# Opening experts worked in half-slots, and the routing counts in 16 bits

### What does this kernel compute?

```python
# stage 1: every expert takes the 64 best tokens of each batch
top_p, top_idx = jax.lax.top_k(probs_et, cap)
xin = jnp.take_along_axis(x[:, None, :, :], top_idx[..., None], axis=2)
h = jax.nn.gelu(jnp.einsum('BElC,ECH->BElH', xin, w1), approximate=False)
y = jnp.einsum('BElH,EHC->BElC', h, w2) * top_p[..., None]
out = jnp.zeros((B, T, C), x.dtype).at[b_idx, top_idx].add(y)
...
# stage 2: every token chooses two experts; its slot is its place in a running count
m1 = jax.nn.one_hot(top1, N_EXPERTS, dtype=x.dtype)
m2 = jax.nn.one_hot(top2, N_EXPERTS, dtype=x.dtype)
loc1 = jnp.cumsum(m1, axis=0) - 1.0
loc2 = jnp.cumsum(m2, axis=0) - 1.0 + m1.sum(0, keepdims=True)
...
h = jax.nn.relu(jnp.einsum('ecd,edf->ecf', buf, w1) + b1[:, None, :])
y = (jnp.einsum('ecf,efd->ecd', h, w2) + b2[:, None, :]) * (1.0 - MOE_TOKEN_DROPOUT)
```

### What was edited?

The first expert of each stage is turned and its hidden layer computed in two halves of 256 slots. In stage 1 the matches of experts 2 to 7 are put between those parts, and VectorE finds experts 0 and 1 before it marks the others. In stage 2 `PICK`, `ONES` and a copy of the triangle (`TRI`, made by GpSimd at the start) are in BF16, the column sums come first, and the choice of the gates (`picked(G12, ...)`) is moved behind the row indices. Three ScalarE activations on one column (`WARM`) are added: an Exp at the start, a Gelu ahead of stage 1 and an Exp behind it.

```diff
-        PICK = carve(XINT, 4352, 2, NT, NE)
+        PICK = carve(XINT, 4352, 2, NT, NE, dt=BF16)
...
-        ONES = sb("ONES", [P, P])
+        ONES = sb("ONES", [P, P], BF16)
+        TRI = sb("TRI", [P, P], BF16)
+        WARM = sb("WARM", [P, 1])
...
+            if opening(e):
+                return ht[:, 0, :, 2 * P * half:2 * P * half + 2 * P]
...
# GpSimd
+            nc.gpsimd.tensor_copy(TRI[:, :], tri).then_inc(g_const, 1)
# ScalarE
+            act.wait_ge(s_const, 64)
+            nc.scalar.activation(WARM[:, :], cst("slot"), ACT.Exp)
...
+            nc.scalar.activation(WARM[:, :], cst("token")[:, 0:1], ACT.Gelu)
...
-            turned(0)
-            hidden(0)
+            for half in range(2):
+                turned(0, half)
+                hidden(0, half)
             turned(1)
...
             hidden(NE - 1, 1)
+            nc.scalar.activation(WARM[:, :], cst("slot"), ACT.Exp)
             attention_rounds_12(act, body)
...
-            turned(NE)
-            hidden(NE)
+            for half in range(2):
+                turned(NE, half)
+                hidden(NE, half)
# VectorE
-            mark(0)
-            for e in range(NE):
-                if e + 1 < NE:
-                    mark(e + 1)
-                find(e)
+            for e in range(2):
+                mark(e)
+                find(e)
+            for e in range(2, NE):
+                mark(e)
+            for e in range(2, NE):
+                find(e)
...
-            picked(G12[:, :, :], PICK, PRR.unsqueeze(1).to_broadcast([P, 2, NT, NE]))
-            dve.wait_ge(p_rte, 2)
+            dve.wait_ge(p_rte, 1)
...
+            dve.wait_ge(p_rte, 2)
             s.step(nc.vector.tensor_tensor(LOC, PS[0][:, 0:2 * NE * NT].rearrange("p (k i e) -> p k i e", k=2, i=NT),
...
             nc.vector.scalar_tensor_tensor(DSTI[:, :], EMPTY[:, :], -1.0, IDS[:, :], ALU.add, ALU.add).then_inc(v_map, 1)
 
+            picked(G12[:, :, :], PICK, PRR.unsqueeze(1).to_broadcast([P, 2, NT, NE]))
# TensorE
-            for e in range(NE):
+            def match(e):
+
                 pe.wait_ge(v_mark, e + 1)
                 wait(pe, v_found, e - 3)
...
+            match(0)
+            match(1)
+            turn_inputs(0, 0)
+            hidden(0, 0)
+            match(2)
+            match(3)
+            turn_inputs(0, 1)
+            hidden(0, 1)
+            for e in range(4, NE):
+                match(e)
+            turn_inputs(1)
             pe.wait_ge(v_find, NE)
             pe.wait_ge(v_found, NE)
-            turn_inputs(0)
-            hidden(0)
-            turn_inputs(1)
...
-            mm(PS[0][:, 0:2 * NT * NE], tri, picks, start=True, stop=True).then_inc(p_rte, 1)
+            pe.wait_ge(g_const, 9)
             mm(PS[1][:, 0:2 * NT * NE], ONES[:, :], picks, start=True, stop=True).then_inc(p_rte, 1)
+            mm(PS[0][:, 0:2 * NT * NE], TRI[:, :], picks, start=True, stop=True).then_inc(p_rte, 1)
...
-            turn_inputs(NE)
-            hidden(NE)
+            for half in range(2):
+                turn_inputs(NE, half)
+                hidden(NE, half)
             gates()
             turn_inputs(NE + 1)
```

More of the change, by code:

```diff
@@ L424, in pieces @@
         def pieces():
-            yield from (("t", 0), ("h", 0), ("t", 1))
+            yield from (("t", 0, 0), ("h", 0, 0), ("t", 0, 1), ("h", 0, 1), ("t", 1))
             for e in range(NE - 3):
@@ L434, in pieces @@
             yield from (("h", e + 1, 1), ("h", e + 2, 1), ("o", e + 1, 2), ("o", e + 1, 3), ("o", e + 2, 2), ("o", e + 2, 3))
-            yield from (("t", NE), ("h", NE), ("t", NE + 1))
+            yield from (("t", NE, 0), ("h", NE, 0), ("t", NE, 1), ("h", NE, 1), ("t", NE + 1))
             for e in range(NE, 2 * NE):
@@ L458, in halved, with opening, turned_at @@
             return NE - 2 <= e < NE
-        def turned_at(e):
-            return AT["t", e] + CT
+        def opening(e):
+            return e % NE == 0
+        def turned_at(e, half=1):
+            return (AT["t", e, half] if opening(e) else AT["t", e]) + CT
         def hidden_at(e):
-            return (AT["h", e, 1] if halved(e) else AT["h", e]) + FT
+            return (AT["h", e, 1] if halved(e) or opening(e) else AT["h", e]) + FT
         def out_at(e, st):
@@ L472, in hidden_part @@
         def hidden_part(e, half):
-            return ht[:, e % 2] if half is None else ht[:, half, :, 2 * P * (e % 2):2 * P * (e % 2) + 2 * P]
+            if half is None:
+                return ht[:, e % 2]
+            if opening(e):
+                return ht[:, 0, :, 2 * P * half:2 * P * half + 2 * P]
+            return ht[:, half, :, 2 * P * (e % 2):2 * P * (e % 2) + 2 * P]
         @block.sync
@@ L658, in _ @@
             nc.gpsimd.tensor_tensor(ROWOFF[:, :], cst("token")[:, 0:1], cst("slot"), ALU.subtract).then_inc(g_const, 1)
-            pool.wait_ge(g_const, 7)
+            nc.gpsimd.tensor_copy(TRI[:, :], tri).then_inc(g_const, 1)
+            pool.wait_ge(g_const, 8)
             nc.gpsimd.tensor_scalar(ROWOFF[:, :], ROWOFF[:, :], 4.0, 5.0, ALU.mult, ALU.subtract).then_inc(g_const, 1)
@@ L901, in _, with turned @@
             nc.scalar.copy(part(1), REST).then_inc(a_topk, 1)
-            def turned(e):
+            nc.scalar.activation(WARM[:, :], cst("token")[:, 0:1], ACT.Gelu)
+            def turned(e, half=None):
+                cols = slice(0, SLOT) if half is None else slice(SLOT // 2 * half, SLOT // 2 * half + SLOT // 2)
                 for c in range(CT):
-                    k = AT["t", e] + c
+                    k = AT[("t", e) if half is None else ("t", e, half)] + c
                     act.wait_ge(p_h, k + 1)
-                    src = PTT[k % 4 // 2][:, k % 2, :]
+                    src = PTT[k % 4 // 2][:, k % 2, cols]
                     if e < NE:
-                        ins = nc.scalar.copy(ZT[e % 2][:, c, :], src)
+                        ins = nc.scalar.copy(ZT[e % 2][:, c, cols], src)
                     else:
-                        ins = nc.scalar.activation(ZT[e % 2][:, c, :], src, ACT.Identity,
+                        ins = nc.scalar.activation(ZT[e % 2][:, c, cols], src, ACT.Identity,
                                                    bias=LNP[:, 3, c:c + 1], scale=LNP[:, 2, c:c + 1])
@@ L916, in hidden @@
                 if e >= 2:
-                    act.wait_ge(p_y, out_at(e - 2 if half is None else NE - 4 + half, 3))
-                if e == NE:
+                    act.wait_ge(p_y, out_at(NE - 4 + half if halved(e) and half is not None else e - 2, 3))
+                if e == NE and half == 0:
                     act.wait_ge(s_b1, 16)
@@ L1288, in _ @@
             s.settle()
-            dve.wait_ge(g_const, 8)
+            dve.wait_ge(g_const, 9)
             def mark(e):
@@ L1661, in _, with turn_inputs @@
                 ins.then_inc(p_find, 1)
-            def turn_inputs(e):
+            def turn_inputs(e, half=None):
                 par = e % 2
                 for c in range(CT):
-                    k = AT["t", e] + c
+                    k = AT[("t", e) if half is None else ("t", e, half)] + c
                     wait(pe, a_h, k - 3)
-                    for st in range(ST):
+                    for st in range(ST) if half is None else range(2 * half, 2 * half + 2):
                         if c == 0:
@@ L1677, in hidden @@
                 pe.wait_ge(s_w1[par], 16 * (e // 2 + 1))
-                pe.wait_ge(a_h, turned_at(e))
+                pe.wait_ge(a_h, turned_at(e, half))
                 cols = slice(0, SLOT) if half is None else slice(SLOT // 2 * half, SLOT // 2 * half + SLOT // 2)
@@ L1691, in outputs @@
                 if st == 0 or (halved(e) and st == 2):
-                    pe.wait_ge(a_h, AT[("h", e) if half is None else ("h", e, half)] + FT)
+                    pe.wait_ge(a_h, hidden_at(e) if half is None else AT["h", e, half] + FT)
                     pe.wait_ge(s_w2[par], 16 * (e // 2 + 1))
```

### Where does the old version spend its time?

One profiled execution on the slowest core, in us unless ns is written; L12 is line 12 of the kernel. 1 busy time (PEld: TensorE's weight loads), 2 busy tenths in 40 slices (PEclk: granted clock), 3 DMA queues, 4 the chain that ended last, 5 costly groups with the idle time before them and its releaser, 6 DMA issues.

```text
span 1258.2 us, 18559 instructions
## 1 busy us (share of the span) xinstructions
PE 1091.7 (87%) x6616; PEld 734.5 (58%) x6616; DVE 595.6 (47%) x2176; ACT 415.3 (33%) x576; POOL 404.0 (32%) x352
## 2 busy tenths in 40 slices
PE   3699998837999999979999999889887289999995
PEld 3356565424666688846666666556553146666665
DVE  4677876563000000266777766878775701111111
ACT  2254444312222211324443445544543032222220
POOL 4353433005143444322211223323320141344433
PEclk9699999867999999979999999999988589999998
DMA  6734554422144333462343322345362032434421
GB/s 178 194 90 132 139 138 115 147 63 72 58 153 149 125 126 101 121 160 86 110 113 108 78 77 77 102 123 132 93 177 86 30 96 68 142 126 120 135 80 39
DMA packets 94640, 140.29 MB, mean 111 GB/s; under 512 B 17560, under 2 KB 74719, under 8 KB 94548
## 3 DMA queue, kind: packets, MB, share of 16 engines
q1 hardware_dynamic: 85332, 114.52, 31.8%
q0 software_dynamic: 9216, 24.58, 6.3%
HBM read 103.41 MB, written 35.66 MB: 111 GB/s over the span
## 4 chain that ended last, share of the span: by engine, by line
PE 70%; DVE 13%; issue 6%; ACT 4%; DMA 4%; POOL 1%; SPq 1%; POOLq 0%; DVEq 0%; ACTq 0%
PE PTT L1684 18%; PE PS L1699 8%; PE PO L1536 8%; PE PS L1477 6%; PE PTT L1521 5%; DVE JUNK L1175 4%; PE PS L1500 4%; PE PM L1699 4%; PE PO L1699 4%; PE PS L1485 3%; PE PM L1561 3%; ACT XINT L870 2%; PE PTT L1519 2%; PE PTT L1526 2%; DVE MX L1170 2%
## 5 line engine op out<-in xcount | busy, mean ns | idle before, releaser
L1684 PE MATMUL PTT<-YALL,WREG 128*128 128x512 f32 (+1 forms) x576 | 227.9, 555 | 3.7 <-issue 2.9
L870 ACT ACTIVATE XINT<-PTT 128x1024 f32<-128x1024 f32 x192 | 191.4, 1025 | 109.4 <-PE PTT L1521 74.7
L1500 PE MATMUL PS<-STK 96*128 96x256 bf16 x768 | 144.1, 290 | 47.2 <-DVE MX L1175 28.0
L1684 PEld LDWEIGHTS PTT<-YALL,WREG 128*128 128x128 f32 x576 | 111.1, 194 | 112.0 <-issue 108.2
L649 POOL TENSOR_TENSOR RSTD<-VE,POWH 128x2 f32<-128x2 f32 x48 | 34.4, 716 | 392.2 <-DVE VE L1010 391.9
L1521 PE MATMUL PTT<-STK 99*128 99x256 bf16 (+1 forms) x768 | 142.0, 284 | 20.6 <-ACT XINT L870 15.5
L1500 PEld LDWEIGHTS PS<-STK 96*128 96x128 bf16 x768 | 58.6, 101 | 128.7 <-DVE MX L1175 62.4
L1699 PE MATMUL PS<-WREG,STK 128*128 128x256 f32 x512 | 113.0, 379 | 0.0
L1521 PEld LDWEIGHTS PTT<-STK 99*128 99x128 bf16 (+1 forms) x768 | 74.6, 101 | 59.4 <-ACT XINT L870 26.0
L1175 DVE CUSTOM_DVE_ANT_0 JUNK<-PS,XINT 128x256 bf16<-128x256 f32 x256 | 94.2, 418 | 31.2 <-PE PS L1500 29.5
L1699 PEld LDWEIGHTS PS<-WREG,STK 128*128 128x128 f32 x512 | 97.4, 190 | 18.2 <-issue 5.7
(11 more groups left out here) (195 smaller groups left out, 1613.2 us busy)
## 6 DMA issues: line engine op xcount, KB each, us to landing
WREG<-in_w SPq DMA_DIRECT2D x32, 1024.0 KB, 6.2
query_key_parts<-QKP SPq DMA_DIRECT2D x24, 768.0 KB, 3.7
STK<-query_key_parts SPq DMA_DIRECT2D x96, 192.0 KB, 3.5
STK<-query_key_parts SPq DMA_DIRECT2D x96, 128.0 KB, 3.5
STK<-query_key_parts SPq DMA_DIRECT2D x96, 64.0 KB, 3.8
YALL<-in_ctxT SPq DMA_DIRECT2D x16, 256.0 KB, 3.1
WQKV<-in_wqkv SPq DMA_DIRECT2D x3, 768.0 KB, 5.1
Xall<-in_x SPq DMA_DIRECT2D x8, 256.0 KB, 6.7
```

The lines of the kernel that those rows point to most:

```text
L870: nc.scalar.activation(PT[pr % 4].rearrange("p h a t -> p (h a t)"), PTT[pr % 2][:, :, :].rearrange("p h k -> p (h k)"), ACT.Exp).then_inc ...
L1500: ins = mm(bk[:, h * T:(h + 1) * T], QS[q.par][0:KSTK, 2 * hp + h, a * P:(a + 1) * P], KS[q.par][0:KSTK, 2 * hp + h, :], start=True, stop= ...
L1684: ins = mm(PTT[k % 4 // 2][:, k % 2, 0:cols.stop - cols.start], W1[par][:, c, f * P:(f + 1) * P], ZT[par][:, c, cols], start=(c == 0), sto ...
```

### How fast was the old version?

| what | value |
|---|---|
| median of 3 runs | 1258.99 us (1258.21 to 1260.54) |
| profiled execution, its own time | 1260.48 us |
| its span, 18,559 instructions | 1258.2 us |
| mean granted TensorE clock | 0.936 |
| busy: PE, VectorE, ScalarE, GpSimd | 87%, 47%, 33%, 32% |
| stage 1: a later expert's hidden layer on PE (from 399.52) | 13.90 us |
| stage 2: a later expert's hidden layer on PE (from 1061.89) | 13.90 us |
| stage 1: start of the second expert's hidden layer | 314.18 us |
| stage 2: start of the second expert's hidden layer | 1033.39 us |
| stage 2: second gather of the first expert starts on GpSimd | 1005.09 us |
| stage 2: copy of the counts from PSUM starts on VectorE | 989.97 us |

### What happened to the run time?

The kernel needs nearly the same time, 0.47% less.

The change is worth 6.0 us: the median went from 1258.21 us (7 runs, 1252.49 to 1261.26) to 1252.24 us (7 runs, 1249.97 to 1255.87), ratio 0.9953 with a 95% interval of 0.9933 to 0.9973. The profiled execution after took 1250.48 us, with a span of 1248.6 us against 1258.2. That is 9.6 us, more than the medians differ, so what two single profiles show must not be summed as if it were the difference of the medians.

What follows compares the result with a forecast made beforehand. With TensorE gapless inside both expert stages, the second expert's hidden-layer start was taken as the bound. Stage 1 0.7 + stage 2 4.6 + start 1.1 + table 0.4 = 6.8 us, from 1259.0 to 1252.2 us, range 1248.7 to 1256.3.

Steps and rivals of the forecast that it cites:

- without a gap: Inside both expert stages TensorE has no gap, so what counts is when the second expert's hidden layer can start.
- Stage 1, forecast 0.7 us: Opening of stage 1: first half turned earlier, less six matches and the second turn with its copy; 0.7 us credited.
- the earlier turn: Stage 1: first half turned near 289.1 instead of after VectorE's marks at 293.00, 3.9 us earlier.
- six matches: Stage 1: matches of up to 0.59 us each between the parts cost 2.7 us in all.
- the second turn: Second half's input turn: with its copy adds some 0.7 us in stage 1; gives back about 1.2 us in stage 2.
- Stage 2, forecast 4.6 us: Opening of stage 2: second expert starts about 4.6 us earlier through counts and halves, the counts' 1.3 us included.
- The 1.3 us of the counts: Stage 2, before the gathers: single-pass counts and the moved gates' pick give 1.3 us.
- the slow-clock loss: Stage 2, first expert's hidden layer: 16.07 against 13.90 us, said to stay.
- The start, forecast 1.1 us: Kernel start: early Exp removes a 1.28 us table load between TensorE's transposes and their copy; 1.1 us after GpSimd's extra copy.
- The table behind stage 1, forecast 0.4 us: Behind stage 1: the added Exp may hide another table load, 0.4 us.
- The rival: Both opening experts: split products keep TensorE at slow clock, 22.7 us lost, about 1275 us; chance of slower 0.03.

### Why was the prediction right, and which of its terms were wrong?

The prediction was 1252.2 us, and the median is 1252.24. The main cause of the outcome is the one it named: both stages' opening experts are through sooner. That the two figures agree within 0.1 us is luck: 6.8 us were forecast from a start of 1259.0 and 6.0 measured from 1258.2, and a term that was too small, one that gave nothing, a lead that was given back in part and an effect that nobody had foreseen cancelled. From the end of the attention to the second expert's hidden layer, stage 1 takes 44.25 us instead of 46.38, and from the last logits to the same point stage 2 takes 46.77 us instead of 51.31. Most of the lead is kept. In stage 1 TensorE is then without a gap. In stage 2, where the prediction said the same, it is not quite: at 1076.00 TensorE waits 0.44 us for a gather, and from the second expert's hidden layer to the end of the kernel it is 226.1 instead of 224.8 us, so 1.3 of the 4.5 us are gone by then. The gain is in the time: with only stage 2's opening in halves the kernel took 1256.05 us against 1258.34 (ratio 0.9976, interval 0.9962 to 0.9990), and with the whole change and 93 idle products (tiny matrix products ahead of stage 1 whose result nobody uses), which put back the instruction fetch described below, it took 1253.02 us against 1258.41, a ratio of 0.9951 (0.9936 to 0.9967), like that of the whole change (0.9953).

- **Stage 1, forecast 0.7 us, measured 2.1 us: mis-sized.** Its own terms, 3.9 for the earlier turn less 2.7 for six matches and 0.7 for the second turn, give 0.5 and not the 0.7 credited. The second gather's rows are turned at 289.81, not near 289.1, since the gather starts 0.22 us earlier and not 0.5 and takes 1.57 us instead of 1.01. But half a turn with its copies is 1.25 us shorter, which was not counted, so the hidden layer starts 4.44 us earlier (291.27 instead of 295.71). The six matches cost 1.70 us and not 2.7: put behind TensorE's own work, most take 0.25 us instead of the 0.59 us that each took when TensorE waited for VectorE between them. The second turn and its copy cost 1.15 us and not 0.7. The halves of the hidden layer are together 0.76 us shorter than the whole. Over the ten profiles the stretch is 44.2 to 44.4 us with the new opening and 45.6 to 46.5 without, since the whole layer took between 16.0 and 16.9 us, so the gain is 1.2 to 2.3 us.
- **Stage 2, forecast 4.6 us, measured 4.5 us, but not the same in every execution.** The 1.3 us of the counts are there (6.61 instead of 7.89 us from the logits to the count copy). The hidden layer starts 5.7 us earlier against the logits, as forecast. The second turn gives back 1.5 us and not 1.2, and the two halves together are 0.35 us shorter than the whole layer. The gain varies by the slow-clock loss: the first half took 8.58 us at a granted clock of 0.83 in the profile after, and 10.20 us at 0.69 in another profile of the same openings, where the second expert started 48.46 us behind the logits. Against the 50.8 to 51.3 us of the six profiles with the whole layer that is 2.4 to 4.5 us gained. The forecast had this loss stay as it was, as the difference of 16.07 and 13.90 us.
- **The counts give their full lead only together with the halves.** With the counts alone (BF16 operands, column sums first, the pick of the gates later) the kernel took 1260.35 us against 1258.34, ratio 1.0010 (0.9991 to 1.0028), so no gain. The hidden layer started 0.43 us earlier and not 1.28: the third gather, which the whole first expert waits for with the fourth, took 2.03 us of GpSimd instead of 1.15. With the halves the counts moved the hidden layer from 27.53 to 26.12 us behind the logits. The prediction added their 1.3 us without asking what follows the first gather; with the halves it happened to be right.
- **The start, forecast 1.1 us, measured nothing: this step failed.** It took the table load (1.28 us, between TensorE's transposes and their copy) to be on the path from ScalarE's row alone, which says what ScalarE waited for and not who waited for ScalarE. The chain of waits of the kernel before goes from the transposes through 5.11 us of projections on TensorE, and the load ended beneath the first of them, which does not need the copy. With the three early loads alone the kernel took 1258.78 us against 1258.34, ratio 1.0004 (0.9988 to 1.0020); the lower end would just allow the 1.5 us forecast for both loads, so it is the chain that decides.
- **The table behind stage 1, forecast 0.4 us: not resolved in the time.** The load now delays a copy by 0.63 us, and the load of 1.28 us at the next Exp, between attention batches 10 and 11, is gone; that stretch takes 25.8 to 26.4 us in the four profiles with the early loads and 26.8 to 27.4 us in the six without.
- **Not in the prediction:** the new opening adds about 70 instructions to TensorE's stream and so moves its instruction fetches. One of them used to fall among the packets of a scatter that GpSimd waits for (5.92 us from scatter to gather); now that takes 3.82 us. Moving it, and all later ones, with 34 such idle products brought the kernel before from 1258.41 to 1255.26 us (ratio 0.9974, interval 0.9959 to 0.9989). With the opening of stage 1 alone, which moves it too, the kernel took 1252.58 us against 1258.34, more than twice the 2.2 us of that opening itself. Put back in the kernel after, it cost nothing that the medians resolve (1253.02 against 1252.24).
- **The rival** was that the split products leave TensorE at its slow clock through both opening experts. They do not: in both stages the second half took 7.14 us at a granted clock of 1.00. The first halves, 8.87 us at 0.80 and 8.58 us at 0.83, hold what is left of the loss.

The medians of the parts do not add: stage 1 alone 5.8 us and stage 2 alone 2.3 us make more than the 6.0 of the whole. Their intervals, 3.4 to 8.2, 1.3 to 4.8 and 3.4 to 8.4 us, would allow them to, so this needs no cause. Two things are seen in the traces all the same. In all four profiles with the BF16 counts the kernel ended 13.3 to 13.4 us after TensorE's last product, against 12.6 to 12.7 in the six without, 0.6 us given back whose cause was not followed. And the last attention batches took between 78.3 and 83.6 us from the last input turn to the last logits in the ten profiles, a spread of 5 us; in the pair before and after, the granted clock of about this stretch was 0.88 and 0.83. What sets it there was not tested.

### What carries over to other kernels?

An opening that waits for four gathers can start on two, and small work for later units can stand between the halves; size such work by what it costs behind other work on the engine, not by what it costs where the engine waits. A term is on the path only if the chain of waits passes through it: an engine's row shows what that engine waited for, and not whether anything waited for it. And when a part alone gives more than its stage shows, look in the stretches behind it for a transfer that a shifted instruction fetch no longer meets, and test it by adding small idle products: empty instructions moved no fetch here.

### What did the runs show of the hardware?

- From an indirect scatter of 128 rows to the gather behind it took 5.5 to 5.9 us in six of six profiles where a 16 KB instruction fetch fell among the packets, and 3.8 us in the four where it did not. On TensorE's stream 68 empty instructions left that fetch at 528.4 us (528.5 without), 34 tiny products moved it to 517.9.
- An indirect gather mostly occupies GpSimd for 1.0 us, and often for 1.95 to 2.04 us while VectorE runs wide operations with BF16 output back to back: in stage 1 of the kernel after while the marks of experts 2 to 7 ran (285.88 to 292.77), in stage 2 while the gates' products ran. Not every one: beside the same products one took 1.15 us in the kernel before (1006.40), and beside the marks one took 1.57 (286.41). The Trainium skill, "SBUF — State Buffer", section "SBUF: two separate sides", says that VectorE and GpSimd share one port pair and that GpSimd cannot write descriptors while an operation of VectorE in its two-port mode holds it. The doubled rows would fit that; whether these operations ran in that mode no row shows.
- At a granted clock of 1.00, 32 products of 256 columns took 7.14 us and 32 of 512 columns 13.90 us. By this estimate (7.14 twice against 13.90) splitting a layer in two costs 0.4 us.
